# Two more seven-product pieces, with low parts of x made by accumulating transfers

### Which function is being tuned?

```python
# x: 4096 x 256, adj: 4096 x 4096, weight: 256 x 256, t: 1, all float32
support = x @ weight
y = (1.0 - t[0]) * support + t[0] * (adj @ support)
out = layernorm(x + y)          # over the 256 features, no scale or shift
```

### What does the change do?

SEVEN goes from 3, 8, 8, 6 pieces by pair to 4, 8, 8, 7. Pair 0 has the form for pieces 9, 11, 12, 14 (before: 9, 11, 13), and pair 3 for 3, 5, 6, 8, 9, 11, 12 (before: up to 11); in the middle pairs piece 12 takes the place of 13. In pair 3, piece 4 becomes a carried piece. The low parts of x pieces 10, 12, 13, 14 and 15 are no longer subtracted by VectorE: ScalarE writes the negative of the high part, and a transfer issued by GpSimd adds the raw piece. The SyncE queue waits for such a transfer before it writes over its staging buffer, and ahead of the first load of residual rows in pair 1 it waits for all five. The residual rows of pairs 1 and 2 are loaded at pieces 14 and 15 of their own pair and no longer at pieces 0 and 1 of the next. In the last pair, `drain` comes after the low parts of the first blocks of the last pieces, and the low part of the second blocks of piece 15 after the first part of z.

```diff
 F4, F5, F6, F7 = range(4)
-SEVEN = ((9, 11, 13), (3, 5, 6, 8, 9, 11, 13, 14), (3, 5, 6, 8, 9, 11, 13, 14), (3, 5, 6, 8, 9, 11))
-CARRIED = ((), (2, 4), (2, 4), (2,))
-FORMED = (5, 6, 8, 9, 11, 13, 14, 3)
+SEVEN = ((9, 11, 12, 14), (3, 5, 6, 8, 9, 11, 12, 14), (3, 5, 6, 8, 9, 11, 12, 14), (3, 5, 6, 8, 9, 11, 12))
+CARRIED = ((), (2, 4), (2, 4), (2, 4))
+X_CARRIED = (10, 12, 13, 14, 15)
+FORMED = (5, 6, 8, 9, 11, 12, 14, 3)
 LATE = FORMED[-1]
 SPARE = 14
-GUEST = 13
+GUEST = 12
 HOSTS = (9, 11)
...
 W_LOAD_AT = 11
-DRAINS = {(1, 0): 0, (2, 0): 1, (3, 0): 2, (3, SEVEN[3][-1] + 2): 3}
+ROWS_AT = PIECES - 2
+DRAINS = {(1, 0): 0, (2, 0): 1, (3, 0): 2}
 LAST = PIECES - 3
...
                 if RING[i][2] == "raw" and (RING[i][0] > 0 or RING[i][1] >= HEAD and RING[i][1] not in HALVED)])
+def x_lows(k):
+    return len([1 for j in range(k + 1) if j not in X_CARRIED])
...
         banks_free = sem("banks_free")
+        x_minus_made = sem("x_minus_made")
+        x_carried_landed = {k: sem(f"x_carried_landed{k}") for k in X_CARRIED}
         lo_made = sem("lo_made")
...
                 if k >= STAGE:
-                    sp.wait_ge(x_lo_made, k + 1 - STAGE)
+                    if k - STAGE in X_CARRIED:
+                        sp.wait_ge(x_carried_landed[k - STAGE], 16)
+                    sp.wait_ge(x_lo_made, x_lows(k - STAGE))
                 sp.dma_start(rows_x[:, (k % STAGE) * PIECE:(k % STAGE + 1) * PIECE, :],
...
                         load_weight(w_again)
-                    if q > 0 and k < 2:
-                        if q == 1:
-                            sp.wait_ge(x_lo_made, PIECES)
-                        else:
-                            sp.wait_ge(stored, (q - 1) * 16)
-                        load_rows(q - 1, 4 * k)
-                        load_rows(q - 1, 4 * k + 2)
+                    if q == 1 and k < 2:
+                        sp.wait_ge(x_lo_made, x_lows(PIECES - 1))
+                        for j in X_CARRIED:
+                            sp.wait_ge(x_carried_landed[j], 16)
+                        load_rows(0, 4 * k)
+                        load_rows(0, 4 * k + 2)
+                    if 0 < q < PAIRS - 1 and k >= ROWS_AT:
+                        sp.wait_ge(stored, q * 16)
+                        load_rows(q, 4 * (k - ROWS_AT))
+                        load_rows(q, 4 * (k - ROWS_AT) + 2)
                     if XT_AT[q] <= k < XT_AT[q] + BLOCKS:
...
+            for i, k in enumerate(X_CARRIED):
+                pool.wait_ge(x_minus_made, i + 1)
+                pool.dma_start(x_lo[:, k * PIECE:(k + 1) * PIECE, :].bitcast(F32),
+                               rows_x[:, (k % STAGE) * PIECE:(k % STAGE + 1) * PIECE, :],
+                               accum_op=ALU.add).then_inc(x_carried_landed[k], 16)
             made = 0
...
                                          ACT.Copy).then_inc(x_hi_made, 1)
+                if k in X_CARRIED:
+                    nc.scalar.activation(x_lo[:, k * PIECE:(k + 1) * PIECE, :],
+                                         rows_x[:, (k % STAGE) * PIECE:(k % STAGE + 1) * PIECE, :],
+                                         ACT.Copy, scale=-1.0).then_inc(x_minus_made, 1)
...
+            keep_p1(PAIRS - 1)
             act.wait_ge(used, SLOT[PAIRS - 1, LAST - 1] + 1)
...
             def x_low(k):
-                if k > 0:
+                if k > 0 and k not in X_CARRIED:
                     stage = slice((k % STAGE) * PIECE, (k % STAGE + 1) * PIECE)
...
                         low_part(LAST + 2, R1_BLOCKS)
+                        drain(q)
                         low_part(LAST + 1, R2_BLOCKS)
-                    if q == PAIRS - 1 and k == LAST + 2:
-                        low_part(LAST + 2, R2_BLOCKS)
                     if q == 0 and HEAD - 1 <= k < PIECES - 1:
...
             last_z(direct(q)[:, 0:2, :], slice(0, 2), ALL_ROWS, 1).then_inc(last_z_made, 1)
+            low_part(LAST + 2, R2_BLOCKS)
             dve.wait_ge(hi_made, HI[q, PIECES - 1] + 1)
...
+                if q == 0 and k in X_CARRIED:
+                    pe.wait_ge(x_carried_landed[k], 16)
                 if q == 0 and k < HEAD:
...
                 if q == 0:
-                    pe.wait_ge(x_lo_made, k + 1)
+                    pe.wait_ge(x_lo_made, x_lows(k))
                 if q == 0 and k in HALVED:
```

### What did one profiled run look like?

How to read it: one execution, slowest core, us unless ns; L and a number is a source line. 1 busy time by engine, 2 the same in 40 slices (tenths; PEclk the granted TensorE clock), 3 DMA queues, 4 the chain that set the end, 5 groups by cost and what they waited for, 6 DMA issues and landing times.

```text
span 367.1 us, 4388 instructions
## 1 busy us (share of the span) xinstructions
PE 360.1 (98%) x1699; PEld 301.5 (82%) x1699; DVE 335.0 (91%) x409; ACT 217.3 (59%) x214; POOL 9.0 (2%) x14
## 2 busy tenths in 40 slices
PE   8999999999999999999999999999999999999993
PEld 6888888888898888888888888888889888878892
DVE  4898999989899999998997999999979999999586
ACT  5768466673774677556647368756374446875012
POOL 0000000000210000000101000000010000000000
PEclk9999999999999999999999999999999999999998
DMA  7999788626979978466488996764579866755002
GB/s 223 393 406 406 247 329 306 237 71 273 234 246 293 378 268 305 170 245 269 130 215 208 371 367 257 287 245 156 153 255 251 340 240 221 251 230 206 2 1 114
DMA packets 21524, 89.93 MB, mean 245 GB/s; under 512 B 2432, under 2 KB 3712, under 8 KB 13568
## 3 DMA queue, kind: packets, MB, share of 16 engines
q1 hardware_dynamic: 18912, 79.96, 58.7%
q0 software_dynamic: 1440, 5.24, 8.0%
q10 hardware_dynamic: 1152, 4.46, 3.1%
HBM read 80.22 MB, written 4.19 MB: 230 GB/s over the span
## 4 chain that ended last, share of the span: by engine, by line
PE 98%; DVE 1%; issue 0%; DVEq 0%; ACT 0%; ACTq 0%
PE banks L888 86%; PE banks L976 6%; PE banks L937 4%; PE banks L882 1%; PE banks L921 1%; PE banks L1033 0%; DVE rows_x L854 0%; DVE stats L723 0%; DVE rows_x L827 0%; DVE last_std L868 0%; DVEq L149 0%; ACT last_half_std L550 0%; DVE idle L758 0%; DVE last_moments L859 0%; DVE last_rough L864 0%
## 5 line engine op out<-in xcount | busy, mean ns | idle before, releaser
L888 PE MATMUL banks<-adj_hi,x_hi 128*128 128x512 f32 (+1 forms) x378 | 144.7, 383 | 0.0
L888 PE MATMUL banks<-adj_lo,x_hi 128*128 128x512 f32 (+1 forms) x378 | 144.6, 382 | 0.0
L888 PE MATMUL banks<-adj_hi,x_lo 128*128 128x512 f32 (+1 forms) x375 | 143.3, 382 | 0.0
L888 PEld LDWEIGHTS banks<-adj_hi,x_hi 128*128 128x128 f32 x378 | 71.1, 188 | 14.3 <-DVE adj_lo L619 0.4
L888 PEld LDWEIGHTS banks<-adj_lo,x_hi 128*128 128x128 f32 x378 | 71.1, 188 | 13.5
L888 PEld LDWEIGHTS banks<-adj_hi,x_lo 128*128 128x128 f32 x375 | 70.5, 188 | 13.9
L418 ACT ACTIVATE adj_hi<-adj_raw 128x2048 fp32r<-128x2048 f32 x34 | 64.3, 1906 | 20.9 <-DMA adj_raw<-adj_cols 14.2
L619 DVE TENSOR_TENSOR adj_lo<-adj_raw,adj_hi 128x2048 fp32r<-128x2048 f32 x27 | 61.4, 2287 | 2.8 <-ACT adj_hi L418 2.4
L429 ACT ACTIVATE adj_hi<-adj_raw 128x1024 fp32r<-128x1024 f32 x25 | 26.6, 1063 | 62.0 <-DVE adj_raw L578 62.0
L625 DVE TENSOR_TENSOR adj_lo<-adj_raw,adj_hi 128x1024 fp32r<-128x1024 f32 x50 | 58.9, 1220 | 0.5
L629 DVE TENSOR_TENSOR sum_lo<-adj_sum,sum_hi 128x1536 fp32r<-128x1536 f32 x25 | 43.9, 1755 | 1.7
(11 more groups left out here) (111 smaller groups left out, 373.8 us busy)
## 6 DMA issues: line engine op xcount, KB each, us to landing
adj_raw<-adj_cols SPq DMA_DIRECT2D x59, 1024.0 KB, 6.0
rows_x<-x_pieces SPq DMA_DIRECT2D x31, 256.0 KB, 5.5
adj_lo<-adj_raw POOLq DMA_DIRECT2D x10, 512.0 KB, 6.7
z<-x_cols SPq DMA_DIRECT2D x16, 256.0 KB, 6.9
out<-rows_x ACTq DMA_DIRECT2D x3, 1024.0 KB, 4.3
adj_raw<-adj_cols SPq DMA_DIRECT2D x11, 256.0 KB, 6.5
adj_raw<-adj_cols SPq DMA_DIRECT2D x4, 512.0 KB, 9.2
out<-rows_x ACTq DMA_DIRECT2D x1, 768.0 KB, 3.2
```

The costliest lines, as they stand in the source:

```text
L888: mm = nc.tensor.matmul(ps, xp, ap, start=(first and i == 0), stop=(last and i == 2))
```

### How long did it take before?

| | before |
|---|---|
| median of 3 runs | 368.99 us (368.92 to 369.5) |
| profiled execution, its own time | 369.49 us |
| its span | 367.1 us |
| TensorE busy | 360.1 us (98%) |
| VectorE busy | 335.0 us (91%) |
| ScalarE busy | 217.3 us (59%) |
| GpSimd busy | 9.0 us (2%) |
| chain that ended last, share on TensorE | 98% |
| TensorE's waits in the trace | 1.2 us in total, once, for the first VectorE instruction |
| DMA moved | 89.93 MB, mean 245 GB/s |

### What did the forecast say?

TensorE, busy 98% of the span, was taken to bound the kernel: 369.0 us less 1.36 us for six matmuls gives 367.6, plus 0.2 us allowed for late matrix pieces of pair 1, 367.8 us, range 367.2 to 369.6.

### Faster or slower?

Slower: a run takes 0.52% more time than it did.

The changed kernel took 371.31 us (median of 14), the kernel before in the same sessions 369.2 us (median of 14). The ratio is 1.0052, 95% interval 1.0041 to 1.0063: slower by half a per cent. The changed kernel also scatters more: 369.75 to 372.57 us against 368.62 to 369.76 us. (One more of its 14 runs, at 376.18 us, was disturbed; it counts in the median and is left out of the ratio.)

The account below looks back on a forecast made before the run.

Parts of the forecast that it names:

- Six matmuls fewer, 1.36 us: TensorE, pairs 0 and 3: two more seven-product pieces remove six matmuls of 0.227 us each, 1.36 us in all.
- The matrix pieces of pair 1 come some 5 us later, priced at 0.2 us: SyncE queue: waiting for the last carried x piece delays pair 1's matrix pieces; 4 us of slack nearly used, 0.2 us allowed.
- No wait on VectorE in pair 0: End of pair 0: VectorE about 2 us ahead of TensorE at 77.9 us, balance only +1.5 us, so no wait expected.
- the landing of the last x transfer: End of pair 0: transfer of twice the size takes 6.7 us; landing at 83.5 to 85.5 us, wanted at 84.5.
- The tail: Before the first last_z: drain of about 5 us moves into VectorE's 3.33 us idle stretch and fits with 0.5 us to spare.
- My strongest way to the other side: Transfer lands 2 us later; TensorE waits about 1 us for x and 2 us at the projection: 369.9 us.

### Why was the prediction wrong?

The prediction was 367.8 us, 0.3% faster; the kernel took 371.31 us, 0.5% slower (ratio 1.0052, interval 1.0041 to 1.0063).

**The main cause.** The fourth seven-product piece of pair 0 makes the last low part of x come about 4 us later: ScalarE, which now has to wait for VectorE's sums of piece 14, came to the last piece of x at 77.7 us where it had been 73.4 us, and SyncE, which waits for that low part before it loads the residual rows, went on at 82.4 us where it had been 78.6 us. The matrix pieces 1 and 2 of pair 1 stood behind that wait in the same queue. VectorE had no spare time in pair 1 to make it good, and TensorE's matmuls started late there by 2.65 us in all (2.97 us by the length of the stage, 90.35 us for 87.38). With nothing changed but the place of the row loads, behind matrix piece 2 and no longer ahead of pieces 1 and 2, pair 1 had no gap and the ratio fell from 1.0052 to 1.0006, about 1.7 of the 1.9 us that the first ratio stands for (the intervals, 1.0041 to 1.0063 and 0.9983 to 1.0029, do not overlap). The queue is half of the cause only: with three pieces in pair 0 and the loads where the change had them, SyncE went on at 78.2 us without the transfers and 78.9 us with them, and pair 1 had no gap in either. The transfers are not needed for this loss: with all low parts of x on VectorE the wait ended at 83.5 us, pair 1 lost 2.7 us, and the ratio was 1.0062.

The Trainium skill, "DMA: Bandwidth & Descriptors", section "Anatomy of one DMA — SWDGE (gpsimd) path", states that DMA engines do not wait on semaphores: the wait is kept by the issuing sequencer before it dispatches. The trace agrees: SyncE waited 14.6 us in all for x transfers around this place, and the matrix transfer written behind the wait was issued at 83.30 us; with the row loads moved behind it, the same transfer was issued at 72.54 us.

**Six matmuls fewer, 1.36 us: right.** The trace has 1693 matmuls where it had 1699. Pair 0 lost 1.44 us in late starts and its stage grew by only 0.80 us; the stage of pair 3, with no new gap, shrank by 1.06 us. The last projection began 2.60 us later all the same.

**The matrix pieces of pair 1 come some 5 us later, priced at 0.2 us: the lateness was right, its path and its price were not.** This is the step that failed. The last x transfer landed at 82.4 us, even earlier than the 83.5 to 85.5 us that I gave it, and ScalarE got its late piece 4.8 us late (90.32 against 85.49). I compared that lateness with one consumer, the projection of z, found 4 us of slack there and allowed 0.2 us. The projection did come through. But the lateness went on through the ring of five buffers: the transfer of the late carried piece landed at 109.0 us and not at 104.5, the buffer behind it was filled late, and VectorE began the sums of piece 5 at 113.99 us and not at 109.38. VectorE is busy to 97% in the 50 us after it, so a lateness of 4.6 us there is kept until TensorE's lead is gone. VectorE had been as busy before the change (48.55 of these 50 us, now 48.67), so this could be read from the old trace. The price was 2.65 us, not 0.2.

**No wait on VectorE in pair 0: right for the kernel as changed, by luck.** The sum counted VectorE's own work (+1.5 us) and not its wait for ScalarE: VectorE stood idle for 2.65 us ahead of the low part of piece 15, which it made from 82.54 to 84.82 us and no longer from 79.67 us on. TensorE came to that piece at 85.67 us; without the 1.44 us that a transfer had cost it ahead of piece 13, an estimate from these rows, it would have come at about 84.2 us and waited. With that one x piece back on VectorE, TensorE waited 1.36 us for VectorE ahead of piece 15, and the time was 370.71 us, close to the changed kernel's 371.31.

**A second term at nothing: the transfer for x piece 13.** I priced only the landing of the last x transfer. The one for x piece 13 was issued at 68.64 us and wanted at about 74.0 us; TensorE started piece 13 1.33 us late, at 75.32 us. The size was misread as well: the transfers of 256 KB took as long as those of 512 KB (medians of 6.6 and 6.8 us), not less. In the kernel with three pieces in pair 0, the five transfers cost about 1.8 us (ratio 0.9964 without, 1.0013 with). Mending both places at once, the row loads behind the matrix pieces and x piece 13 on VectorE, did not help: 371.22 us where I had expected 367.8. Pair 1 was free of gaps, but the last x transfer took 7.3 us and held TensorE for 2.40 us ahead of piece 15, and the lower clock after that stop cost about 1.5 us more.

**The tail: right.** VectorE's idle time ahead of the first z of the tail shrank from 3.33 to 0.96 us and TensorE did not wait. The part of the change in pair 3 alone, with pair 0 put back to three pieces without transfers, took 368.34 us (ratio 0.9964). My strongest way to the other side, an x transfer landing 2 us late, named neither the VectorE lateness in pair 1 nor piece 13; its 369.9 us came out too low.

What stays open: whether the late starts of 0.38 us that the kernel before had in pair 3, and which are gone with the change, are there in every execution (the part of the change in pair 3 gains 1.3 us by the ratio, interval 0.8 to 1.9, where its matmuls explain 0.68 us), and why the last x transfer took 3.3 us in the changed kernel and 7.3 us in the one with both edits.

### What carries over to other kernels?

A wait put into an in-order DMA queue delays all that is written behind it, and its price is not read at the next consumer but at the first engine down the line that has no spare time: follow the late buffer through the ring to that engine. An engine busy to 97% in the next stage, as VectorE here, cannot make a lateness good, so check what lead the bottleneck has there before giving it more work one stage earlier. Adding up an engine's own work says when it is done only if no other engine has to answer in between: here VectorE's sum came out at +1.5 us, and it started the low part of piece 15 2.9 us later. Write loads that nobody wants soon behind those of the busy stream, and when several transfers take over a computation, compare each landing with its own deadline, not just the last.

### What did the runs show of the hardware?

The accumulating transfers issued by GpSimd took about as long for 256 KB as for 512 KB, and varied widely. DMA issues of the changed kernel (output, input, queue, count, KB each, median us to landing); single ones of 256 KB took 3.3 to 8.7 us:

```profile
adj_lo<-adj_raw POOLq DMA_DIRECT2D x12, 512.0 KB, 6.8
...
x_lo<-rows_x POOLq DMA_DIRECT2D x5, 256.0 KB, 6.6
```

TensorE's granted clock fell to 0.50 (1.2 GHz) for 3.4 us in two of the profiled executions, shortly after it had been idle for 1.97 and 2.40 us; matmuls started 0.43 us apart meanwhile, which cost about 1.5 us on top of the stop. After idle times of 1.17, 1.36 and 1.72 us in three others it stayed at 1.00. The Trainium skill, "TensorE: Matmul & The Clock Gate", section "What's actually happening", tells of a clock gate with two levels, 1.2 and 2.4 GHz; the two levels agree with the granted clock of 0.50 and 1.00 here.
